# Two buffers for a pass's products, and the selection made after the product

### Which function is being tuned?

```python
h = (x @ W).reshape(N_NODES, HEADS, HEAD_DIM)
el = jnp.einsum('nhd,hd->nh', h, al)
er = jnp.einsum('nhd,hd->nh', h, ar)
e = leaky_relu(el[src] + er[dst], 0.2)
ex = jnp.exp(e - segment_max(e, dst)[dst])
a = ex / segment_sum(ex, dst)[dst]
msg = h[src] * a[:, :, None]
out = segment_sum(msg, dst, num_segments=N_NODES)
```

### What does the change do?

`msg` becomes two buffers, chosen by the parity of the pass. `messages` no longer stands behind the wait for `agg_done`; the selection becomes a function `select` of its own, called after `messages`, with that wait ahead of it, and it now gives `msg_ready`. TensorE reads the buffer of the pass's parity. For a tile's first pass `messages` comes ahead of `divide`, and the tile's `iota_t` is made earlier. Two small arrays (`mv`, `rstd`) now lie in the second product buffer, which is not in use when they are.

```diff
-        msg = sb("msg", [P, CH, MSG])
+        msg = sb("msg", [P, 2, CH, MSG])
...
                     dve_v.tensor_reduce(lg2[:], uv_p[:, 0:CH * PARTS * UV].rearrange("p (c k w) -> p c w k", k=PARTS, w=UV), AX.X, ALU.add)
                     dve.drain()
+                    if opening:
+                        dve_v.tensor_scalar(iota_t[:], iota, base[:, bass.ds(T, 1)], None, ALU.add)
...
                     selectT(g_next, T_next, selT_ready[l])
-                    if opening:
-                        dve_v.tensor_scalar(iota_t[:], iota, base[:, bass.ds(T, 1)], None, ALU.add)
-                        dve.drain()
+
+                def messages(g, n):
+
+                    dve.wait_ge(ex_ready[l], n)
+                    dve_v.tensor_tensor(
+                        msg[:, bass.ds(n % 2, 1), :, :].rearrange("p a c (h d) -> p (a c) h d", h=H),
+                        rows_of(g)[:, :, 0:MSG].rearrange("p c (h d) -> p c h d", h=H),
+                        ex_p.unsqueeze(3).to_broadcast([P, CH, H, D + 1]), ALU.mult)
+
+                def select(g, n):
+
                     dve.wait_ge(agg_done[l], n)
                     dve_v.tensor_tensor(sel[:], iota_t[:].unsqueeze(1).to_broadcast([P, CH, P]),
                                         meta[:, bass.ds(g % RING, 1), :, 1:2].rearrange("p a c w -> p (a c) w").to_broadcast([P, CH, P]),
-                                        ALU.is_equal)
-
-                def messages(g, n):
-
-                    dve.wait_ge(ex_ready[l], n)
-                    dve_v.tensor_tensor(
-                        msg[:].rearrange("p c (h d) -> p c h d", h=H),
-                        rows_of(g)[:, :, 0:MSG].rearrange("p c (h d) -> p c h d", h=H),
-                        ex_p.unsqueeze(3).to_broadcast([P, CH, H, D + 1]), ALU.mult).then_inc(msg_ready[l], 1)
+                                        ALU.is_equal).then_inc(msg_ready[l], 1)
...
                     logits(T, first, n_first, first + 1, T, True)
+                    messages(first, n_first)
                     if previous is not None:
                         divide(previous)
-                    messages(first, n_first)
+                    select(first, n_first)
...
                             logits(T, g, n, g + 1, T)
                             messages(g, n)
+                            select(g, n)
...
-                        last = pe.matmul(acc[:, 0:MSG], sel[:, c, :], msg[:, c, :], start=False, stop=False)
+                        last = pe.matmul(acc[:, 0:MSG], sel[:, c, :], msg[:, bass.ds(m % 2, 1), c, :].rearrange("p a m -> p (a m)"), start=False, stop=False)
```

More of the change, by code:

```diff
@@ L137, in build @@
         ismall = sb("ismall", [P, 64], I32)
-        mv = sb("mv", [P, NT, 2])
         bst = sb("bst", [P, 7, 6])
         bag = sb("bag", [P, 7, 2])
-        rstd = sb("rstd", [P, NT])
         deviate = sb("deviate", [P, 1])[:]
@@ L152, in build @@
         arbc = region[:, 2816:2816 + LAYERS * C].rearrange("p (l c) -> p l c", c=C)
-        d16 = msg[:, :, :].rearrange("p c m -> p (c m)")[:, 0:EP // P // 2].bitcast(U16)
+        d16 = msg[:, 0, :, :].rearrange("p c m -> p (c m)")[:, 0:EP // P // 2].bitcast(U16)
         hit = gat[:, :, :, :].rearrange("p a b c -> p (a b c)")
@@ L156, in build @@
         span_flag = ismall[0:1, 8:9]
-        seg = msg[:, :, :].rearrange("p c m -> p (c m)")[:, 0:H * P].rearrange("p (h n) -> p h n", h=H)
+        second = msg[:, 1, :, :].rearrange("p c m -> p (c m)")
+        mv = second[:, 0:2 * NT].rearrange("p (t w) -> p t w", w=2)
+        rstd = second[:, 2 * NT:3 * NT]
+        seg = msg[:, 0, :, :].rearrange("p c m -> p (c m)")[:, 0:H * P].rearrange("p (h n) -> p h n", h=H)
         neg = region[:, 256:768]
@@ L405, in _ @@
             act.wait_ge(var_ready, 1)
-            act.activation(rstd[:], rstd[:], ACT.Sqrt).then_inc(std_ready, 1)
+            act.activation(rstd, rstd, ACT.Sqrt).then_inc(std_ready, 1)
             def first_copy(T, b, turn):
@@ L643, in _ @@
             norm_stats(lambda i, j: res_tile(7 * i + j), mv)
-            dve_v.tensor_scalar(rstd[:], mv[:, :, 1], EPS, None, ALU.add).then_inc(var_ready, 1)
+            dve_v.tensor_scalar(rstd, mv[:, :, 1], EPS, None, ALU.add).then_inc(var_ready, 1)
             dve.wait_ge(d_in, 16)
@@ L750, in _ @@
             dve.wait_ge(std_ready, 1)
-            dve_v.reciprocal(rstd[:], rstd[:])
+            dve_v.reciprocal(rstd, rstd)
             dve.drain()
@@ L1028, in pairs @@
                     messages(last, n_last)
+                    select(last, n_last)
                     after(4)
```

### Where does the old version spend its time?

How to read it: one execution, slowest core, us unless ns; L and a number is a source line. 1 busy time by engine, 2 the same in 40 slices (tenths; PEclk the granted TensorE clock), 3 DMA queues, 4 the chain that set the end, 5 groups by cost and what they waited for, 6 DMA issues and landing times.

```text
span 8259.9 us, 136817 instructions
## 1 busy us (share of the span) xinstructions
PE 5906.4 (72%) x28326; PEld 4603.0 (56%) x28327; DVE 4802.7 (58%) x10758; ACT 1963.7 (24%) x5913; POOL 4607.8 (56%) x4723
## 2 busy tenths in 40 slices
PE   3666666666665666666666656677788888888889
PEld 2444444545544444444455444456667777777778
DVE  4555666666665556666666665555555555555554
ACT  2001111111110000011111100023344445555555
POOL 0767667666556667666666547665544443333331
PEclk9667778888886667777777776689999999999999
DMA  4555555555444455454444445444433332222221
GB/s 164 133 128 132 131 128 135 133 131 130 124 121 115 125 127 133 124 130 124 117 117 121 112 97 133 125 110 105 100 90 87 83 78 73 75 71 68 68 66 39
DMA packets 638572, 909.78 MB, mean 110 GB/s; under 512 B 271425, under 2 KB 484554, under 8 KB 638410
## 3 DMA queue, kind: packets, MB, share of 16 engines
q0 software_dynamic: 226368, 676.39, 31.8%
q1 hardware_dynamic: 369546, 192.99, 10.1%
q10 hardware_dynamic: 42624, 40.02, 1.5%
HBM read 868.05 MB, written 40.87 MB: 110 GB/s over the span
## 4 chain that ended last, share of the span: by engine, by line
PE 50%; DVEq 18%; DVE 14%; issue 10%; DMA 3%; ACT 2%; POOL 2%; SPq 1%; ACTq 0%; POOLq 0%
PE bank L1256 33%; PE bank L1182 8%; DVEq L957 7%; DVE msg L974 6%; PE bank L1193 6%; DVEq L238 3%; DVE sel L967 3%; DVEq L993 2%; DMA dstb<-dst_d 2%; POOL gat L355 2%; DVEq L1021 1%; DVE region L1036 1%; ACT L468 1%; PE bank L1136 1%; PE bank L1301 1%
## 5 line engine op out<-in xcount | busy, mean ns | idle before, releaser
L355 POOL DMA_INDIRECT gat<-table,meta x4716 | 4606.7, 977 | 3563.0 <-SPq L337 2204.4
L1256 PE MATMUL bank<-msg,sel 128*128 128x264 f32 x10560 | 3647.4, 504 | 1807.9 <-DVE msg L974 1802.8
L1256 PEld LDWEIGHTS bank<-msg,sel 128*128 128x128 f32 x10560 | 2442.0, 242 | 2432.3 <-DVE msg L974 1953.3
L974 DVE TENSOR_TENSOR msg<-gat,bank 128x1056 f32<-128x1056 f32 x1320 | 1646.3, 1247 | 596.5 <-ACT bank L475 596.5
L967 DVE TENSOR_TENSOR sel<-iota_t,meta 128x512 f32<-128x512 f32 x1320 | 912.2, 691 | 1187.3 <-PE bank L1256 1160.4
L473 ACT ACTIVATE ex<-lg 128x32 f32<-128x32 f32 x1320 | 299.0, 227 | 4875.0 <-DVE lg L961 4856.2
L1182 PEld LDWEIGHTS bank<-xT,w 128*128 128x128 f32 x6272 | 779.2, 199 | 29.0 <-issue 10.7
L1182 PE MATMUL bank<-xT,w 128*128 128x128 f32 x6272 | 792.0, 282 | 0.0
L956 DVE TENSOR_REDUCE lg<-bank 128x64 f32<-128x192 f32 x1320 | 464.5, 352 | 541.1 <-issue 408.4
L1193 PE MATMUL bank<-w,region 128*128 128x256 f32 x3136 | 746.9, 381 | 0.0
L1228 PEld LDWEIGHTS bank<-uvb,selT 128*128 128x128 bf16 x5292 | 350.0, 107 | 586.0 <-issue 240.6
(11 more groups left out here) (185 smaller groups left out, 2557.1 us busy)
## 6 DMA issues: line engine op xcount, KB each, us to landing
dstb<-dst_d SPq DMA_DIRECT2D x1179, 128.0 KB
gat<-table,meta POOLq DMA_INDIRECT x4716
meta<-in_edges SPq DMA_DIRECT2D x1179, 4.0 KB
table<-hrow ACTq DMA_DIRECT2D x98, 140.0 KB, 2.8
w<-in_W SPq DMA_DIRECT2D x2, 4096.0 KB
table<-hrow SPq DMA_DIRECT2D x49, 140.0 KB, 1.8
region<-xnT_d ACTq DMA_DIRECT2D x50, 128.0 KB
region<-qT_d ACTq DMA_DIRECT2D x50, 128.0 KB, 3.4
```

Of the source, the lines that this page charges most:

```text
L355: pool.indirect_dma_start(gat[:, r, c, :], None, table[l], bass.IndirectOffsetOnAxis(meta[:, r, c, 0:1].bitcast(U32), 0)).then_inc(s_done, 16)
L974: dve_v.tensor_tensor(msg[:].rearrange("p c (h d) -> p c h d", h=H), rows_of(g)[:, :, 0:MSG].rearrange("p c (h d) -> p c h d", h=H), ex_p. ...
L1256: last = pe.matmul(acc[:, 0:MSG], sel[:, c, :], msg[:, c, :], start=False, stop=False)
```

### How long did it take before?

| what | before |
|---|---|
| time, median of 3 runs | 8270.1 us (8256.08 to 8281.94) |
| profiled execution, its own time | 8261.63 us |
| its span in the profile | 8259.9 us |
| mean granted TensorE clock | 0.82 |
| TensorE matmul busy | 5906.4 us (72%) |
| VectorE busy | 4802.7 us (58%) |
| GpSimd busy | 4607.8 us (56%) |
| ScalarE busy | 1963.7 us (24%) |
| chain that ended last: TensorE / VectorE / VectorE's sequencer | 50% / 14% / 18% |

### Did it help?

Run time went down by 2.5%.

The kernel after takes 8062.0 us (median of 8 runs, 8056.8 to 8070.7) against 8268.3 us before (8 runs): a ratio of 0.9752, 95% interval 0.9735 to 0.977. It is 206 us faster, where 520 us were forecast; the slow end of the range, 7990 us, would have been 278 us.

What follows compares the result with a forecast made beforehand. In most passes TensorE was taken to be bound by a chain through VectorE, selection then product. Gains of 240, 130 and 150 us for layers 2, 1 and 3 sum to 520 us, giving 7750 us, range 7560 to 7990 us.

Steps and rivals of the forecast that it cites:

- The product leaves the path: Between two aggregations only the selection stays, as VectorE makes the product while TensorE works; TensorE's idle falls from 1.92 to about 0.8 us.
- the gain left in each layer: Saving per layer as SyncE and GpSimd become the limit: 240 us in layer 2, 130 in layer 1, 150 in layer 3.
- The other two terms: Layer 1: 130 us, taken to stand nearer the supply limit; layer 3: 150 us, where expert work fills TensorE between passes.
- 1.0 us a pass where TensorE waits now, some 900 us in all: TensorE's wait before aggregations: the change taken alone, before any limit from supply, saves 1.0 us a pass, some 900 us.
- Loads and gathers as the next limit: SyncE's index loads (5.13 us each) and GpSimd's four gathers (5.1 us a load) hold passes near 5.2 us, not 4.7.
- the forecast's cut from 900 to 520 us: Over the three layers, some 900 us for the change alone became 520 us, with SyncE's and GpSimd's pace as next limit.
- The selection behind a late product: Layer 3, where the product waits for ScalarE's weights: the selection comes on top; slower case, about 190 times 0.69 us.
- The address: TensorE's reading of the product buffer by parity may cost a tenth or two of a us; slower case, 0.1 us in 1320 passes.

### Why was the prediction wrong?

The main cause of the measured 206 us is that the product left the path between two aggregations: a pass at TensorE's lower clock that took 5.97 us takes 4.93 us, and one at the full clock that took 4.12 us takes 3.63 us where loads and gathers don't hold it. With SyncE's loads of the broadcast destinations and half of the gathers left out in both kernels (light loads and light gathers, in short) that is worth 636 us (8275.2 to 7639.2 us). With them in, 430 us of these don't appear: passes then wait for loads and gathers, which the kernel before hardly did (8275.1 us with them, 8275.2 us without). The selection, which still stands on the path, is a second brake: made ahead of the product and off TensorE's path it gives 325 us with all loads and gathers in. The two figures overlap and can't be added.

- **The product leaves the path: right where TensorE runs at its lower clock.** There a pass fell by 1.0 us, as forecast.
- **The step that failed: the gain left in each layer, 240 us for the second, 130 us for the first and 150 us for the third.** They measured 123, 62 and 20 us. The 240 us were two thirds of the time that SyncE had stood waiting for a free ring slot (356 us in the 2300 us that were read), as if passes could use that much up. They used a third: over the whole second layer this wait fell from 374.5 to 247.8 us, while VectorE waited 234 us there for gathered rows (45 us before). The other two terms had no working of their own. And the selection that stays on the path has no place in the terms of the first two layers. With it off the path SyncE's wait in the second layer fell to 139 us, so that nearly two thirds were used, and the three layers took 74, 85 and 152 us less than after the change, and 135, 208 and 172 us less than before it, close to the forecast. The 150 us of the third layer had no deduction for loads and gathers, yet with both light it gained 139 us and with them in full 20 us.
- **Too high as well: "1.0 us a pass where TensorE waits now, some 900 us in all".** It was read from one pass at the lower clock (3.9 us of aggregation) and put on all passes. Before the change 40%, 55% and 29% of the passes of the three layers had an aggregation of over 3 us; the others took 2.05 us in the median. There VectorE, which had waited 2.66 us for the aggregation's end in the pass that was read, waited only 0.46 us in one at the full clock, so there was little to win by not waiting: what is left is VectorE's own sequence of a pass, six operations and a wait for ScalarE. With light loads and gathers that sequence took 3.63 us where the pass had taken 4.12 us: 0.5 us, not 1.0. And the 900 us were meant as idle time of TensorE before aggregations. That fell by 263 us (1807.9 to 1544.8), or by 354 us with light loads and gathers. Most of the 636 us stands in the record as shorter busy time at a higher granted clock: 510 us.
- **Loads and gathers as the next limit: right in kind.** With either made light the kernel after gained 78 or 76 us, with both 423 us. That the forecast's cut from 900 to 520 us is near the runs' 636 to 206 us is luck, since the gross and the terms were both too high.
- **The selection behind a late product: named, but priced only for the third layer and only as a loss there.** It costs in all layers, as the figures above show. VectorE's wait for ScalarE (1032 us after the change, 597 us before) was the place in which the selection used to be made.
- **The address, "a tenth or two more" a pass: right in size, though no row stood behind it.** The step from VectorE's signal to the first matmul grew from 0.05 to 0.19 us in the median and was 0.05 us again with fixed addresses; of the whole time fixed addresses gave back 90 us, 0.07 us a pass.

Three things stay open. How much of the 325 us came from a ring slot that is freed earlier by the product's signal was not separated. No run has both the light loads and gathers and the selection off the path. And in layer 3 the start of a tile got slower: from the last aggregation of one tile to the first of the next 9.40 us instead of 8.83 on average, and from there to the second 11.35 us instead of 10.54, some 67 us in the layer. Loads and gathers aren't the reason (with both light 9.50 and 11.35 us after the change, 8.89 and 10.55 us before it). With the selection off the path the two take 8.55 and 10.48 us, though TensorE's wait for the divided sums is then the longest (155.6 us in the run before the change, 239.7 us after it, 280.1 us with the selection off the path). That speaks for the selection behind a late product and against the division, which now stands behind the tile's first product; that this is all of it is not shown.

### What carries over to other kernels?

Read the gap that a change is to close at each clock and in each stage, and ask in each what else fills it: an engine's idle time of the same 2 us was two serial operations in one stage and a full sequence of six in another. When an operation is moved off a path, look at what the order was hiding before: here the selection had filled the wait for ScalarE. A supplier's idle time is not all yours to use: here a third of SyncE's went into the gain. And where two suppliers run at nearly the same pace, making one quicker may show little: here lightening either gave under 80 us, and both 423 us.

### What did the runs show of the hardware?

TensorE's idle time in the whole span is nearly the same before and after: 8259.9 - 5906.4 = 2353.5 us and 8055.5 - 5682.7 = 2372.8 us. The saved time stands in the record as 224 us less busy time for the same number of matmuls, with a mean granted clock that rose from 0.820 to 0.865; with loads of destinations and half of the gathers left out it was 0.816 before the change and 0.896 after. An aggregation takes 3.88 us at the 1.2 GHz level and 2.04 us at 2.4 GHz, and passes with one of over 3 us fell from 40, 55 and 29% to 36, 41 and 24% in the three layers. In a pass at the lower level that was read TensorE had idled 1.92 us before an aggregation, and in one after the change 1.0 us; over all passes the mean went from 1.37 to 1.17 us. The Trainium skill, "TensorE: Matmul & The Clock Gate", section "Part 1: The HAM clock gate", says that "the default state is throttled, and activity releases the throttle"; beside it, the granted clock here rose with shorter pauses before aggregations, while TensorE's busy share of the span did not rise (72% and 71%). No run here holds the clock fixed, so how much of the gain is the clock's own is not shown.
